# Ten rare experts in 896 slots instead of eight in 512, in a transformer block with a mixture of experts

## The chip, the core and the metric

The kernel runs on one core of one Trainium2 chip. The metric is the device time of one execution in microseconds (us), as the median of several runs. Engines are named as in the profile: PE (TensorE, PEld its weight loads), DVE (VectorE), ACT (ScalarE), POOL (GpSimd) and SP (SyncE, which issues DMAs).

## What is computed

Sixteen batches of 256 tokens with 128 features (4096 tokens) go through causal attention and then through a mixture of 64 experts with 6 chosen for each token:

```python
x = x + ga * attention(layernorm(x) * (1 + ca) + sa)
h = layernorm(x) * (1 + cb) + sb                       # 4096 x 128
scores = sigmoid(h @ gate_w.T) + gate_bias             # 64 experts in 8 groups
group_scores = scores.reshape(T, 8, 8).max(-1)         # the best 4 groups stay
topk_w, topk_i = top_k(scores * mask, 6)
comb = zeros(T, 64).at[topk_i].add(topk_w / (sum(topk_w) + 1e-8))
h_e = silu(x @ eg_w[e].T) * (x @ eu_w[e].T)            # 64 hidden features for each expert
routed = einsum('eti,ehi,te->th', h_e, ed_w, comb)
y = shared + routed                                    # shared: two experts for all tokens
x = x + gb * y
```

The bias has a wide spread, so the choice is uneven. Counted from the reference with its drawn inputs (seed 0), 26 experts are chosen at all. Their tokens, from the fewest: 2, 2, 5, 5, 7, 9, 150, 164, 198, 252, 687, 738, 739, 954, 964, 970, 1224, 1287, 1537, 1713, 1732, 1886, 2078, 2369, 2427, 2477. Running sums at the sixth, eighth, tenth and eleventh: 30, 344, 794, 1481. In the first 2048 tokens alone the ten largest counts are 1260, 1226, 1147, 1000, 985, 863, 855, 756, 624 and 614; the next is 491.

## The kernel before

**Passes.** Tokens are worked in 8 chunks of 512. Attention and routing come first, then a pass for the two shared experts, and then one *pass* for each pair of other experts: both experts' 64 hidden features fill 128 partitions, and every chunk goes through PE gate and up products (three float32r matmuls each, lines 1156 to 1158), ACT silu (L874), POOL `weighted = silu * comb` (L730), DVE `hidden = up * weighted` (L1529), a PE down product and the DVE sum into `acc` (L1541). In an *exact* pass the down product is one float32 product, which the trace shows as two matmuls (L1174). In a *split* pass ACT and DVE make a high and a low half of `hidden` (L891, L1534), and the product is three matmuls (L1165 to L1168). Passes 0 to 3 are exact and pass 4 is split; these five are written out (`STATIC_PASSES`). A loop of every engine follows, with two split passes in each turn; then come the rare experts and two tail passes, both exact.

**Which experts.** An expert is *rare* if it is among the `RARE` least chosen and the running sum of tokens up to it fits `SLOTS`; tokens of rare experts are gathered into slots. All others that are chosen (*often*) need a place in a pass. Passes 0 to 2 must start before the counts are complete, so they take *early* experts: those that have more than `SLOTS` tokens in the first 2048 (`common_early`, threshold `float(SLOTS)`). They take places 0, 1, ...; `base` is the number of early experts but at least `FIRST`, 6, and the other often experts get places from `base` on. A place below `base` without an expert is loaded as a pair's half with coefficients of zero. The number of places sets the loop's turns:

```python
v.tensor_scalar(base[:], count_ps1, float(FIRST), None, ALU.max)
v.tensor_tensor(n_act[:], count_ps2, base[0:1, :], ALU.add)
ranked(v.tensor_scalar(before[:], loop_start[:], n_act[:], None, ALU.is_lt))
link(v.tensor_reduce(n_loops[:], before[:], AX_X, ALU.add))
link(v.tensor_scalar(n_loops[:], n_loops[:], 1.0, None, ALU.max))
```

`loop_start` holds `FIXED`, `FIXED + 4`, `FIXED + 8`, ..., where `FIXED` is twice the number of static and tail passes; `count_ps2` is the number of often experts less the early ones.

**Rare experts.** In the static passes small steps run between chunks: `ranks` on DVE (lines 1766 to 1794), a few matmuls, the slot index, four gathers on POOL (L760, indirect DMAs from the table `tab`), scaling (L1614, L1618) and transposes (L1222, L1227). SP loads the weights of the rare experts (L539, L541) and rows of their coefficients (L550). After the loop the four rare pairs run in turn on 512 slots (L1246, L1247 gate and up, L919, L769, L1633, L1252 down). In the first tail pass the result is transposed back and scaled, and POOL writes it with four scatters (L775), each of which waits for the one before to land. The order on each engine is the order in the code, with the places given by (pass, chunk) pairs such as `GATHER_AT` and `SCATTER_AT`; 7 and 8 stand for the two tail passes.

## Time and profile before

| what | value |
|---|---|
| runs | 319.04, 322.12, 322.87 us; median 322.12 |
| profiled execution | 319.35 us, of which 317.5 us span and 1.85 us around it |
| mean granted TensorE clock | 0.989 of 2.4 GHz |
| busy | PE 286.7 us (90%), DVE 237.7, POOL 188.9, ACT 150.5 |

A group of instructions has a count: L730 stands 72 times, eight for each pass over all tokens, so nine passes ran. The span divides into 120.4 us up to the first of them, nine passes with the rare experts ahead of the last two, and the end.

### The profile page before, as it was taken

The page shows a single profiled execution, that of the slowest core. Times are in us where ns is not written, and L with a number is a line of the kernel's source. Part 1 is how long each engine was busy: PE and PEld are TensorE (multiplying, and loading weights), DVE is VectorE, ACT ScalarE, POOL GpSimd, SP SyncE. Part 2 cuts the span into 40 slices and gives each one's busy share as a digit, 9 for nine tenths or more (in the row PEclk, how much of TensorE's full clock was granted, in tenths as well). Part 3 has the DMA queues.
Part 4 walks back from the last instruction along what each step waited for, and adds up shares of the span by engine and source line. Part 5 has one row for each costly group of instructions (what it writes and reads, how often), then busy time and mean ns, then how long its engine had stood idle before and what let it go on. Part 6 is the DMA issues. An engine that isn't in the chain of part 4 may idle for free.

```text
span 317.5 us, 5376 instructions
## 1 busy us (share of the span) xinstructions
PE 286.7 (90%) x1384; PEld 205.7 (65%) x1384; DVE 237.7 (75%) x775; ACT 150.5 (47%) x340; POOL 188.9 (60%) x204
## 2 busy tenths in 40 slices
PE   8989998679887699999999997989899999997983
PEld 5468887568874476666666564657788736664651
DVE  3758789999889876959759664797999953743664
ACT  1256886687797573223222213445566533322542
POOL 4133556585577965755547458873786944657440
PEclk9999999999999999999999999999999999997997
DMA  5292876678887297936709549694396920660854
GB/s 150 37 312 63 226 216 138 198 179 184 223 224 159 53 212 178 218 61 147 142 14 230 110 107 232 174 231 77 79 212 176 216 34 0 145 130 25 229 168 132
DMA packets 50445, 47.95 MB, mean 151 GB/s; under 512 B 15184, under 2 KB 46064, under 8 KB 48240
## 3 DMA queue, kind: packets, MB, share of 16 engines
q1 hardware_dynamic: 49888, 45.78, 61.1%
q0 software_dynamic: 448, 1.70, 1.7%
q8 instruction: 11, 0.18, 0.3%
q10 hardware_dynamic: 80, 0.13, 0.2%
q14 instruction: 18, 0.15, 0.2%
HBM read 36.32 MB, written 17.58 MB: 170 GB/s over the span
## 4 chain that ended last, share of the span: by engine, by line
PE 39%; DVE 17%; issue 11%; POOL 10%; ACT 7%; DMA 7%; SPq 6%; ACTq 1%; POOLq 1%; DVEq 0%
PE bank L1174 8%; PE bank L1156 7%; PE bank L1158 6%; PE bank L1157 6%; POOL weighted L730 5%; DMA x_all<-x 3%; ACT probs L838 2%; DVE stats L1377 2%; SPq L539 2%; ACT hid_hi L891 1%; SPq L541 1%; DVE hidden L1529 1%; DVE neg_max L1408 1%; PE bank L1102 1%; DVE x_all L1421 1%
## 5 line engine op out<-in xcount | busy, mean ns | idle before, releaser
L730 POOL TENSOR_TENSOR weighted<-silu,comb_b 128x512 f32<-128x512 f32 x72 | 94.7, 1316 | 55.0 <-ACT silu L874 54.6
L874 ACT ACTIVATE silu<-bank 128x512 f32<-128x512 f32 x80 | 47.8, 598 | 86.8 <-PE bank L1158 79.3
L1156 PE MATMUL bank<-h_hi,gu_lo 128*128 128x512 f32 x160 | 82.1, 513 | 0.8 <-ACT silu L874 0.6
L1529 DVE TENSOR_TENSOR hidden<-bank,weighted 128x512 f32<-128x512 f32 x72 | 49.3, 685 | 44.0 <-POOL weighted L730 43.7
L1158 PE MATMUL bank<-h_hi,gu_hi 128*128 128x512 f32 x160 | 63.4, 396 | 0.0
L1157 PE MATMUL bank<-h_lo,gu_hi 128*128 128x512 f32 x160 | 63.2, 395 | 0.0
L1541 DVE TENSOR_TENSOR acc<-bank,acc 128x512 f32<-128x512 f32 x74 | 50.1, 678 | 0.1
L1156 PEld LDWEIGHTS bank<-h_hi,gu_lo 128*128 128x128 f32 x160 | 30.2, 189 | 16.7 <-issue 11.7
L1157 PEld LDWEIGHTS bank<-h_lo,gu_hi 128*128 128x128 f32 x160 | 30.4, 190 | 14.7 <-issue 10.3
L1158 PEld LDWEIGHTS bank<-h_hi,gu_hi 128*128 128x128 f32 x160 | 30.3, 189 | 6.9
L1174 PE MATMUL bank<-hidden,wd_full 128*128 128x512 f32 x64 | 32.9, 595 | 1.6 <-DVE acc L1541 1.6
L644 POOL TENSOR_TENSOR rstd<-var_eps,half_neg 128x4 f32<-128x4 f32 x16 | 17.2, 1075 | 27.4 <-DVE var_eps L1392 27.3
L891 ACT CAST hid_hi<-hidden 128x512 fp32r<-128x512 f32 x24 | 14.9, 622 | 18.5 <-DVE hidden L1529 16.3
L1534 DVE TENSOR_TENSOR hid_lo<-hidden,hid_hi 128x512 fp32r<-128x512 f32 x24 | 19.9, 830 | 4.1 <-ACT hid_hi L891 2.1
L1174 PE MATMUL bank<-hidden,wd_raw 128*128 128x512 f32 x32 | 17.0, 612 | 3.6 <-DVE acc L1541 2.2
L1377 DVE BATCH_NORM_STATS2 stats<-x_all 128x6 f32<-128x128 f32 x64 | 13.8, 277 | 3.9 <-DMA x_all<-x 3.8
L838 ACT ACTIVATE probs<-bank,neg_max 128x128 f32<-128x128 f32 (+1 forms) x32 | 13.1, 422 | 6.6 <-DVE neg_max L1408 6.6
L1174 PEld LDWEIGHTS bank<-hidden,wd_full 128*128 128x128 f32 x64 | 11.8, 189 | 5.0 <-DVE acc L1541 2.6
L811 ACT ACTIVATE xn<-x_all,shift,rstd 128x128 f32<-128x128 f32 x32 | 13.3, 502 | 2.3 <-POOL shift L647 2.3
L801 ACT ACTIVATE hT<-bank,modT 128x256 f32<-128x256 f32 x16 | 8.1, 559 | 12.8 <-PE bank L1045 12.8
L1399 DVE TENSOR_SCALAR xn<-x_all,mean_var,rstd 128x128 f32<-128x128 f32 x32 | 11.0, 405 | 2.4 <-POOL rstd L644 2.4
L652 POOL CAST h_hi<-h2T 128x512 fp32r<-128x512 f32 x8 | 5.1, 634 | 12.3 <-ACT h2T L801 12.3
(257 smaller groups left out, 552.4 us busy)
## 6 DMA issues: line engine op xcount, KB each, us to landing
comb_b<-comb_dram SPq DMA_DIRECT2D x34, 512.0 KB, 7.5
tab<-mod_dram SPq DMA_DIRECT2D x16, 384.0 KB, 7.2
x_all<-x SPq DMA_DIRECT2D x8, 256.0 KB, 6.7
tab<-x_all SPq DMA_DIRECT2D x8, 256.0 KB, 2.8
x_dram<-x_all SPq DMA_DIRECT2D x8, 256.0 KB, 3.4
tab<-xn SPq DMA_DIRECT2D x8, 256.0 KB, 3.5
x_all<-x_dram SPq DMA_DIRECT2D x8, 256.0 KB, 5.0
out<-y_both SPq DMA_DIRECT2D x8, 256.0 KB, 2.3
```

What stands on the lines that cost most here:

```text
L730: nc.gpsimd.tensor_tensor(weighted[c % 2][:], silu[c % 2][:], comb_b[u][:, chunk_cols(c)], ALU.mult).then_inc(weighted_done, 1)
L838: ins = nc.scalar.activation(probs[:, q, w], attn_ps[q][:, w], ACT.Exp, bias=neg_max[:, 2 * q + r:2 * q + r + 1], accum_out=sums[:, 2 * q ...
L874: nc.scalar.activation(silu[c % 2][:], gate_ps[c % 2][:], ACT.Silu).then_inc(silu_done, 1)
L891: nc.scalar.copy(hid_hi[c % 2][:], hidden[c % 2][:]).then_inc(high_done, 1)
L1156: nc.tensor.matmul(dst[:], gu_lo[u][:, half, :], hi, start=True, stop=False)
L1157: nc.tensor.matmul(dst[:], gu_hi[u][:, half, :], lo, start=False, stop=False)
L1158: nc.tensor.matmul(dst[:], gu_hi[u][:, half, :], hi, start=False, stop=True).then_inc(done, 1)
L1174: nc.tensor.matmul(out_ps[c % 2][:], wd[:], hidden[c % 2][:], start=True, stop=True).then_inc(down_mm, 1)
L1377: ins = v.bn_stats(stats[k][:, t, :], x_all[:, TPC * c + t, :])
L1529: v.tensor_tensor(hidden[c % 2][:], up_bank(c, ups)[:], weighted[c % 2][:], ALU.mult).then_inc(hidden_done, 1)
L1534: v.tensor_tensor(hid_lo[c % 2][:], hidden[c % 2][:], hid_hi[c % 2][:], ALU.subtract).then_inc(low_done, 1)
L1541: v.tensor_tensor(a, out_ps[c % 2][:], a, ALU.add).then_inc(acc_done, 1)
```

## The change

Ten rare experts instead of eight, in seven tiles of 128 slots instead of four. The six least chosen are worked on the first 128 slots only (three pairs as one unit of 3 x 128 columns), the other two pairs on all 896 slots, in one unit of 512 and one of 384 columns each: five units. Four passes are static instead of five, and the fourth is exact except for its last two down products. `FIXED` becomes 12. The rank steps 0 to 2 stand in front of pass 0, and all later rare steps stand about one pass earlier. The threshold of `common_early` is `SLOTS` as before, now 896. Some copies share larger tensors, and one product of the slot index (`hot_scaled`) goes from DVE to ACT.

```diff
-STATIC_PASSES, TAIL_PASSES, FIRST = 5, 2, 6
+STATIC_PASSES, TAIL_PASSES, FIRST = 4, 2, 6
 FIXED = 2 * (STATIC_PASSES + TAIL_PASSES)
 MAX_LOOPS = -(-(E + FIRST - FIXED) // 4)
 LIST = FIXED + 4 * MAX_LOOPS
...
-SLOTS = CT
+SLOTS = 7 * P
 SB_ = SLOTS // P
-RARE = 8
-RPAIRS = RARE // 2
+RARE, FEWEST, FEW_SLOTS = 10, 6, P
+RPAIRS, FPAIRS = RARE // 2, FEWEST // 2
 RW = 32
 RH = SLOTS // RW
...
-GATHER_AT = ((3, 2), (3, 6), (3, 7), (4, 0))
-SCATTER_AT = ((ROWS_OUT, 6), (ROWS_OUT, 7), (FINAL, 0), (FINAL, 1))
+EXACT_CHUNKS = NC_ - 2
+GATHER_AT = ((2, 6), (2, 7), (3, 0), (3, 1), (3, 2), (3, 3), (3, 4))
+SCATTER_AT = tuple((ROWS_OUT, c) for c in range(3, NC_)) + ((FINAL, 0), (FINAL, 1))
+RARE_UNITS = ((FPAIRS, 0, CT), (FPAIRS + 1, 0, CT), (0, 0, FPAIRS * P), (FPAIRS, CT, SLOTS - CT), (FPAIRS + 1, CT, SLOTS - CT))
+FEW_UNIT, LOW_UNITS = 2, 3
+ROWS_TOGETHER = CT // P
...
-            def load_pass(q, u, who=None):
+            def load_pass_weights(q, u, who=None):
 
                 who = who or experts_of([lists[0:1, bass.ds(2 * q + k, 1)] for k in range(2)])
                 sp.wait_ge(pair_split, q * NC_)
                 load_weights(who, u)
-                if not isinstance(q, int) or q > 1:
-                    sp.wait_ge(down_mm, q * NC_ + 1)
+                return who
+
+            def load_pass_comb(q, u, who):
+
+                sp.wait_ge(weighted_done, q * NC_)
                 load_combs(who, u)
...
-            def load_rare_weights():
...
+            def load_rare_weights(ranks):
...
             load_pass(3, 0)
-            load_rare_weights()
-            load_pass(4, 1)
+            load_rare_weights(range(FEWEST))
             last = sp.value_load(ends[0:1, 0:1], min_val=STATIC_PASSES + 2, max_val=STATIC_PASSES + 2 * MAX_LOOPS)
             with sp.Fori(STATIC_PASSES, last, 2) as q:
-                load_pass(q, 0)
-                load_pass(q + 1, 1)
+                load_pass(q, 1)
+                load_pass(q + 1, 0)
+            load_rare_weights(range(FEWEST, RARE))
+            who = load_pass_weights(last, 1)
             load_rare_comb()
-            load_pass(last, 0)
-            load_pass(last + 1, 1)
+            load_pass_comb(last, 1, who)
+            load_pass(last + 1, 0)
...
             def scatter(b):
-                pool.wait_ge(rare_y, 1)
+                pool.wait_ge(rare_y, 1 if b < ROWS_TOGETHER else 2)
                 wait(pool, scattered, 16 * b)
...
-                if stage == 0 and c == 6:
+                if stage == 0 and c == 3:
...
-                if stage == 4 and c == 5:
+                if stage == 3 and c == 5:
+                    pe.wait_ge(gathered[0], 16 * ROWS_TOGETHER)
+                    rare_transposes(rare_ps, range(ROWS_TOGETHER), ROW_COMB, E, rare_combT_mm)
+                if stage == 3 and c == 6:
                     pe.wait_ge(rare_h, 1)
-                    for k in range(TPC):
-                        ins = nc.tensor.transpose(rare_ps[:, k * P:(k + 1) * P], rows[k][:, 0:D], ident[:])
-                    ins.then_inc(rareT_mm, 1)
-                if stage == 4 and c == 7:
+                    pe.wait_ge(rare_combT_done, 1)
+                    rare_transposes(rare_ps, range(ROWS_TOGETHER), ROW_XN, D, rareT_mm)
+                if stage == 3 and c == 7:
                     pe.wait_ge(rareT_done, 1)
-                    for k in range(TPC):
-                        ins = nc.tensor.transpose(rare_ps[0:E, k * P:(k + 1) * P], rows[k][:, ROW_COMB:ROW_COMB + E], ident[:])
-                    ins.then_inc(rare_combT_mm, 1)
+                    pe.wait_ge(gathered[1], 16 * (SB_ - ROWS_TOGETHER))
+                    rare_transposes(rare_ps, range(ROWS_TOGETHER, SB_), ROW_COMB, E, rare_combT_mm)
                 if stage == ROWS_OUT and c == 0:
-                    rare_down(RPAIRS - 1)
...
                 if stage == ROWS_OUT and c == 1:
-                    pe.wait_ge(rare_sum_done, 1)
-                    for k in range(TPC):
-                        ins = nc.tensor.transpose(rare_ps[:, k * P:(k + 1) * P], sum_r[:, k * P:(k + 1) * P], ident[:])
+                    pe.wait_ge(rare_sum_done, 2)
+                    for k in range(SB_):
+                        dst, src, n = (rare_ps, sum_r[0], k) if k < ROWS_TOGETHER else (rare_ps2, sum_r[1], k - ROWS_TOGETHER)
+                        ins = nc.tensor.transpose(dst[:, n * P:(n + 1) * P], src[:, n * P:(n + 1) * P], ident[:])
                     ins.then_inc(rare_sum_mm, 1)
...
+                pair, first, n = RARE_UNITS[j]
                 if j == 0:
+                    pe.wait_ge(rare_h, 2)
+                    pe.wait_ge(hidden_done, steps(at, -3))
+                    rare_transposes(rare_ps2, range(ROWS_TOGETHER, SB_), ROW_XN, D, rareT_mm)
                     pe.wait_ge(rare_w_in, 32 * RARE)
                     pe.wait_ge(rareT_done, 1)
+                if j == LOW_UNITS:
+                    pe.wait_ge(rareT_done, 2)
                 if j < 2:
                     pe.wait_ge(hidden_done, steps(at, j - 2))
                 else:
                     pe.wait_ge(rare_hidden, j - 1)
-                nc.tensor.matmul(gate_ps[j % 2][:], gu_r[j][:, 0, :], rareT, start=True, stop=True).then_inc(rare_gate_mm, 1)
-                nc.tensor.matmul(up_ps[j % 2][:], gu_r[j][:, 1, :], rareT, start=True, stop=True).then_inc(rare_up_mm, 1)
+                for half, dst, done in ((0, gate_ps[j % 2], rare_gate_mm), (1, up_ps[j % 2], rare_up_mm)):
+                    if j == FEW_UNIT:
+                        for k in range(FPAIRS):
+                            ins = nc.tensor.matmul(dst[:, k * P:(k + 1) * P], gu_r[k][:, half, :], rareT[:, 0:FEW_SLOTS],
+                                                   start=True, stop=True)
+                    else:
+                        ins = nc.tensor.matmul(dst[:, 0:n], gu_r[pair][:, half, :], rareT[:, first:first + n],
+                                               start=True, stop=True)
+                    ins.then_inc(done, 1)
...
+                if stage == 0 and c < 2:
+                    ranks(3 + c)
+                if stage == 0 and c == 4:
                     dve.wait_ge(code_copied, 1)
...
+                if stage == 1 and c == 0:
+                    lists_known()
+                    dve.wait_ge(code_done, 2)
+                    for n in range(2):
+                        v.tensor_scalar(member[:, NT * n:NT * (n + 1)], member_code[:], 2.0 - n, None,
+                                        ALU.is_equal).then_inc(member_done, 1)
...
-                    ranked(v.tensor_scalar(few[:], rank_e[:], float(RARE), None, ALU.is_le))
+                    ranked(v.tensor_scalar(few[:], rank_e[:], float(FEWEST), float(FEW_SLOTS - SLOTS), ALU.is_le, ALU.mult))
+                    ranked(v.tensor_scalar(tier[:], rank_e[:], float(FEWEST), 1.0, ALU.is_le, ALU.add))
                     after_rank()
-                    ranked(v.scalar_tensor_tensor(out=rare_e[:], in0=cum_e[:], scalar=float(SLOTS), in1=few[:],
+                    ranked(v.scalar_tensor_tensor(out=room[:], in0=few[:], scalar=float(SLOTS), in1=cum_e[:],
+                                                  op0=ALU.add, op1=ALU.is_ge))
+                    after_rank()
+                    ranked(v.scalar_tensor_tensor(out=rare_e[:], in0=rank_e[:], scalar=float(RARE), in1=room[:],
                                                   op0=ALU.is_le, op1=ALU.mult))
...
+            for step in range(3):
+                ranks(step)
+            dve.wait_ge(hidden_done, NC_)
+            dve.wait_ge(acc_done, FP32_STEPS)
+            sums_pass(0, NC_, 0, 2)
+            sums_pass(NC_, NC_, 1)
+            sums_pass(2 * NC_, NC_, 2)
+            sums_pass(3 * NC_, EXACT_CHUNKS, 3)
```

**Order on POOL, from the middle of pass 2 on.** Before, six chunks of `weighted` pass (the last three of pass 2 and the first three of pass 3) ahead of the first gather (`x_all<-tab`):

```order
L730 TENSOR_TENSOR weighted<-silu,comb_b 128x512 x6
L760 DMA x_all<-tab,index 128x704
L730 TENSOR_TENSOR weighted<-silu,comb_b 128x512
L736 TENSOR_TENSOR gu_lo<-gu_raw,gu_hi 128x128
L730 TENSOR_TENSOR weighted<-silu,comb_b 128x512
L738 TENSOR_TENSOR gu_lo<-gu_raw,gu_hi 128x128
L730 TENSOR_TENSOR weighted<-silu,comb_b 128x512
L742 TENSOR_TENSOR wd_lo<-wd_raw,wd_hi 128x128
L730 TENSOR_TENSOR weighted<-silu,comb_b 128x512
L760 DMA x_all<-tab,index 128x704
L730 TENSOR_TENSOR weighted<-silu,comb_b 128x512
L760 DMA x_all<-tab,index 128x704
```

Now, from the chunk after the `gu_lo` split of pass 2 on:

```order
L759 TENSOR_TENSOR weighted<-silu,comb_b 128x512
L771 TENSOR_TENSOR wd_lo<-wd_raw,wd_hi 128x128
L759 TENSOR_TENSOR weighted<-silu,comb_b 128x512
L789 DMA x_all<-tab,index 128x704
L759 TENSOR_TENSOR weighted<-silu,comb_b 128x512
L789 DMA x_all<-tab,index 128x704
L759 TENSOR_TENSOR weighted<-silu,comb_b 128x512
L789 DMA x_all<-tab,index 128x704
L759 TENSOR_TENSOR weighted<-silu,comb_b 128x512
L789 DMA x_all<-tab,index 128x704
L759 TENSOR_TENSOR weighted<-silu,comb_b 128x512
L789 DMA x_all<-tab,index 128x704
```

Gathers stand behind seven chunks in a row, from pass 2's seventh to pass 3's fifth, instead of four in all.

**Order on POOL, first tail pass.** Before, from its seventh chunk on, scatters (`x_dram<-x_all`) stand behind chunks 6 and 7 and behind the last pass's chunks 0 and 1:

```order
L729 REGISTER_ALU
L730 TENSOR_TENSOR weighted<-silu,comb_b 128x512
L775 DMA x_dram<-x_all,index 4224x128
L729 REGISTER_ALU
L730 TENSOR_TENSOR weighted<-silu,comb_b 128x512
L775 DMA x_dram<-x_all,index 4224x128
L725 ISA
L729 REGISTER_ALU
L730 TENSOR_TENSOR weighted<-silu,comb_b 128x512
```

Now the first stands behind chunk 3, between the two `gu_lo` splits:

```order
L759 TENSOR_TENSOR weighted<-silu,comb_b 128x512
L764 REGISTER_ALU
L765 TENSOR_TENSOR gu_lo<-gu_raw,gu_hi 128x128
L805 DMA x_dram<-x_all,index 4224x128
L758 REGISTER_ALU
L759 TENSOR_TENSOR weighted<-silu,comb_b 128x512
L767 TENSOR_TENSOR gu_lo<-gu_raw,gu_hi 128x128
L805 DMA x_dram<-x_all,index 4224x128
L758 REGISTER_ALU
L759 TENSOR_TENSOR weighted<-silu,comb_b 128x512
L805 DMA x_dram<-x_all,index 4224x128
```

Seven scatters stand in this row, up to the last pass's chunk 1.

**Order on SP, behind the loop.** Before, the branch of the loop is followed by the rare coefficient rows (eight of them):

```order
L585 COMPARE_AND_BRANCH
L549 TENSOR_LOAD rare_list
L549 ISA x2
L550 ISA
L550 DMA hT<-rare_dram 64x512
L549 TENSOR_LOAD rare_list
```

Now the branch is followed by the weights of four rare experts (ranks 7 to 10),

```order
L610 COMPARE_AND_BRANCH
L561 TENSOR_LOAD rare_list
L561 ISA x2
L562 ISA
L562 DMA ga_all<-w_gu 128x2x64
L564 ISA
L564 DMA ga_all<-w_down 64x128
```

then the weights of the first tail pass, and only then the coefficient rows:

```order
L528 DMA wd_raw<-w_down 64x128
L528 ISA
L528 DMA wd_raw<-w_down 64x128
L572 TENSOR_LOAD rare_list
L572 ISA x2
L577 ISA
L577 DMA up_sb<-rare_dram 64x128
```

There are ten rows, six of 128 columns and four of 896; the tail pass's own coefficients (`comb_b`) come behind them.

## Rows read from the trace of the kernel before

**Rows 1.** The page: the span, and the groups (busy us, mean ns | idle before).
```profile
span 317.5 us, 5376 instructions
L730 POOL TENSOR_TENSOR weighted<-silu,comb_b 128x512 f32<-128x512 f32 x72 | 94.7, 1316 | 55.0 <-ACT silu L874 54.6
```

**Rows 2.** Stretches: length, busy us of each engine (count), clock, DMA share, GB/s.
```profile
200.16:221.20 21.04, 19.43 (x84) 14.36 (x83) 18.46 (x26) 9.81 (x18) 13.96 (x12) 1.00 0.70 168
221.20:238.09 16.89, 15.81 (x68) 12.30 (x67) 15.10 (x23) 10.57 (x19) 12.89 (x12) 1.00 0.63 136
238.09:254.40 16.31, 16.22 (x69) 12.69 (x69) 15.58 (x26) 9.67 (x18) 12.53 (x11) 1.00 0.85 195
254.40:265.30 10.90, 10.48 (x28) 4.79 (x27) 4.99 (x8) 3.52 (x6) 5.10 (x5) 1.00 0.13 19
```

**Rows 3.** Timeline of DVE: start, us, instruction; the comparison that counts loop turns.
```profile
143.05 0.22 DVE L1804 TENSOR_SCALAR before<-loop_start,n_act 1x14 f32<-1x14 f32 x1
```

**Rows 4.** Timeline of POOL, two neighbouring chunks of an exact pass.
```profile
122.63 1.28 POOL L730 TENSOR_TENSOR weighted<-silu,comb_b 128x512 f32<-128x512 f32 x1 [0.91 <-ACT silu L874]
124.88 1.27 POOL L730 TENSOR_TENSOR weighted<-silu,comb_b 128x512 f32<-128x512 f32 x1 [0.97 <-ACT silu L874]
```

**Rows 5.** Timeline of SP (first and last rare weight) and POOL, around pass 3.
```profile
168.56 0.59 SPq L539 DMA_DIRECT2D ga_all<-w_gu  x1
...
183.30 0.50 SPq L541 DMA_DIRECT2D ga_all<-w_down  x1
```
```profile
191.38 0.45 POOL L736 TENSOR_TENSOR gu_lo<-gu_raw,gu_hi 128x128 fp32r<-128x128 f32 x1 [2.73 <-ACT wd_hi L935]
```

**Rows 6.** Timeline of POOL, the third gather and the chunk ahead of it.
```profile
197.69 1.30 POOL L730 TENSOR_TENSOR weighted<-silu,comb_b 128x512 f32<-128x512 f32 x1
199.15 0.99 POOL L760 DMA_INDIRECT x_all<-tab,index  x1 [0.15 <-issue]
```

**Rows 7.** Timeline of DVE and PE in pass 4: scaling and transposes of rare rows.
```profile
211.36 1.75 DVE L1618 TENSOR_TENSOR x_all<-x_all 128x512 f32<-128x512 f32 x1
```
```profile
213.17 0.66 PE L1222 MATMUL bank<-ident,x_all 128*128 128x128 f32 x4 [1.19 <-DVE x_all L1618]
```

**Rows 8.** Timeline of POOL where the loop is entered.
```profile
217.41 1.28 POOL L730 TENSOR_TENSOR weighted<-silu,comb_b 128x512 f32<-128x512 f32 x1 [0.88 <-ACT silu L874]
221.88 2.99 POOL L730 TENSOR_TENSOR weighted<-silu,comb_b 128x512 f32<-128x512 f32 x2 [3.19 <-ACT silu L874]
```

**Rows 9.** Timeline of DVE in pass 0: the idle ahead of it and a rank step.
```profile
121.90 0.69 DVE L1529 TENSOR_TENSOR hidden<-bank,weighted 128x512 f32<-128x512 f32 x1 [4.28 <-POOL weighted L730]
...
125.14 1.05 DVE L1770 TENSOR_SCALAR wkT_sb<-wqT_sb 128x64 f32<-128x64 f32 x1
```

**Rows 10.** Timeline of PE over the rare pairs: first gate product, the last pair's, and a down product.
```profile
253.14 1.13 PE L1246 MATMUL bank<-xn,ga_all 128*128 128x512 f32 x2
...
261.06 1.02 PE L1246 MATMUL bank<-xn,ga_all 128*128 128x512 f32 x2
...
262.78 1.02 PE L1252 MATMUL bank<-probs,ga_all 128*128 128x512 f32 x2
```

**Rows 11.** Timeline of SP: four rare coefficient rows.
```profile
229.95 4.15 SPq L550 DMA_DIRECT2D hT<-rare_dram  x4
```

**Rows 12.** Timeline of POOL and PE in the two tail passes: three scatters and a PE wait.
```profile
281.12 1.04 POOL L775 DMA_INDIRECT x_dram<-x_all,index  x1 [0.16 <-issue]
...
285.60 1.02 POOL L775 DMA_INDIRECT x_dram<-x_all,index  x1 [2.12 <-DMA x_dram<-x_all,index]
...
288.64 1.01 POOL L775 DMA_INDIRECT x_dram<-x_all,index  x1 [0.71 <-DMA x_dram<-x_all,index]
```
```profile
289.47 1.37 PE L1174 MATMUL bank<-hidden,wd_raw 128*128 128x512 f32 x2 [2.21 <-DVE acc L1541]
```

**Rows 13.** Stretches of the last pass, columns as in Rows 2.
```profile
290.03:293.87 3.84, 3.84 (x11) 2.50 (x9) 1.89 (x3) 1.46 (x3) 2.97 (x3) 0.56 0.10 34
...
294.00:296.00 2.00, 2.00 (x9) 1.35 (x8) 1.29 (x2) 0.83 (x2) 0.26 (x2) 1.00 0.40 112
```

More of the change, by code:

```diff
@@ L925, in activation_pass @@
+            def activation_pass(at, u, exact_chunks=0, after_split=True, then=SPLIT, stage=None):
+                if stage == STATIC_PASSES - 1:
+                    act_e.sem_inc(high_done, steps(at, exact_chunks - 1))
                 for c in range(NC_):
+                    if stage == ROWS_OUT and c < 2:
+                        act_e.wait_ge(rare_weighted, len(RARE_UNITS) - c)
                     silu_step(at, c)
-                    if not exact and (c > 0 or after_split):
+                    if c > exact_chunks or (c == 0 and exact_chunks == 0 and after_split):
@@ L1191, in expert_pass, with rare_transposes @@
                     rare_products(stage, c)
+            def rare_transposes(dst, tiles_of, column, n, done):
+                for k, b in enumerate(tiles_of):
+                    ins = nc.tensor.transpose(dst[0:n, k * P:(k + 1) * P], rows[b][:, column:column + n], ident[:])
+                ins.then_inc(done, 1)
             def rare_products(stage, c):
-                if stage == 0 and c == 6:
+                if stage == 0 and c == 3:
                     pe.wait_ge(rare_cols, 1)
@@ L1826, in _ @@
                 sums_pass(at + NC_)
-            for j in range(RPAIRS):
+            for j in range(len(RARE_UNITS)):
                 rare_hidden_step(j)
-            sums_pass(last, True, ROWS_OUT, 2)
+            sums_pass(last, NC_, ROWS_OUT, 2)
             last = last + NC_
```

302 lines of the change are left out of this document (176 added, 126 removed).

## The prediction

> **What bounds the kernel now.** I read the page first. The span is 317.5 us, and the group of `weighted` stands 72 times [rows 1]. At eight chunks for a pass that is nine passes, with a rare stage ahead of the last two. Then I cut the span by pass. A split pass inside the loop takes 16.31 us, and PE is busy for 16.22 of them [rows 2], so PE sets its pace, 2.04 us for a chunk. In an exact pass two neighbouring chunks stand 2.25 us apart on POOL, which itself sat idle for 0.97 of them [rows 4]: PE again. The rare stage takes 10.90 us with PE busy for 10.48 [rows 2]. So the time is, to a first approximation, the number of passes times 16 to 18 us, and what other engines do matters only where PE has to wait. The first question is therefore not how the new steps are ordered, but how many passes run.
>
> **How many passes.** The loop's turns come from the comparison on DVE at 143.05 [rows 3], which is data dependent and which I work out from the counts. Before: the eight least chosen hold 344 tokens, which fits 512, so 26 - 8 = 18 are often. Ten have over 512 tokens in the first half, so ten are early, `base` is max(10, 6) = 10, and there are 10 + 8 = 18 places. `loop_start` is 14, 18, ...; only 14 is less than 18: one turn, and 5 + 2 + 2 = 9 passes. That is what the trace shows, so the counts are those on the chip.
>
> Now: the sixth running sum is 30, within 128, and the tenth is 794, within 896, so ten are rare and 16 are often. Sixteen fill eight passes. But the threshold for an early expert is now 896, and only five have more than that in the first half (985 is the fifth, 863 the sixth). `base` is max(5, 6) = 6, the other 16 - 5 = 11 get places 6 to 16, and place 5 stays empty. That makes 17 places. `loop_start` is 12, 16, 20; both 12 and 16 are less than 17: two turns, and 4 + 4 + 2 = **ten passes**. One wasted place buys a whole turn. The change gives one pass more, not one less.
>
> **The sum, against the profiled execution of 319.35 us.**
>
> 1. One pass more. The static split pass becomes part of the loop, and a fourth loop pass comes on top: 16.3 us, the pass of 16.31 in [rows 2].
>
> 2. A second turn of the loop. The trace of before never jumps back. The nearest row is the entry into the loop: `weighted` stands 4.47 us apart there (217.41 to 221.88) instead of 2.04 [rows 8], with ACT's issue of a DMA in it. Bounds for a jump back: 0 and 2.4 us. I take 1.0, since the entry also holds the load of the bound and a DMA issue, which are not repeated.
>
> 3. Passes 3 and 4 before, pass 3 now. Out go a wait of POOL of 2.73 us for `wd_hi` [rows 5], behind 16 rare weight DMAs that SP issued from 168.56 to 183.30; now SP has 12 of these there, and its coefficient loads may start as soon as the last `weighted` of two passes before is done. That is worth about 2.3 us. Four gathers go in, now seven. Each takes 0.99 us on POOL, and with the wait of 0.15 and `weighted` of 1.30 a chunk lasts 2.44 instead of 2.25 [rows 6]: 0.2 each, and about 0.7 where a `gu_lo` split stands in the same chunk (two of the seven). Five at 0.2 and two at 0.7 make 2.4, against some 1.9 for the four before, the first of which waited for its index. Eleven transposes instead of eight cost 0.2. The scaling (1.75 us for one instruction) held PE for 1.19 us in pass 4 [rows 7]; now only one chunk lies between scaling and transposes, and PE asks for the last three gathers three chunks after they are issued, so I allow 1.4 more. The three parts (-2.3, +0.7, +1.4) come to about 0. Ends: -3 and +3.
>
> 4. Rank steps in front. DVE sat idle for 4.28 us ahead of its first `hidden` [rows 9]. The moved steps are nine small instructions, the longest 1.05 us [rows 9]; I estimate 3.6 us for all, and they can start only when the last count is there, a little over a microsecond into the idle. So `hidden` starts up to 0.7 us late, which DVE makes up in the next chunks. Behind the steps on DVE is only that `hidden`, for which PE's down product waits. I take 0.3, ends 0 and 0.7. The tiny matmuls that move between passes 0 and 2 are the same in number and cost the same wherever they stand.
>
> 5. The rare stage. Products of 512 columns start 0.86 us apart (261.06 to 262.78, two steps [rows 10]). Before, 11 stood ahead of the tail pass: 9.5 us. Now 6 of 512 columns and 8 of 384 (three of 128 for the unit of six experts), at three quarters: 5.2 + 5.2 = 10.4. With three transposes in front, +1.4 us. Ends: 0.5, and 3 if the smaller units wait for the round trip through ACT, POOL and DVE, as PE has little cover there.
>
> 6. Start of the first tail pass: two copies of the sum instead of one on ACT, seven transposes instead of four, and waits for the last units before `silu` and `weighted`: +1.2 us, ends 0.3 and 2. The scaling of seven tiles on DVE lies beside PE's work.
>
> 7. Scatters. The second one starts 4.48 us after the first and the third 3.04 us after that [rows 12], since each waits for the one before to land, and `weighted` of the next chunk is queued behind it on POOL, DVE's `hidden` behind that, and PE's down product last. A chunk with a scatter takes 3.04 instead of 2.25 us. Three more: 3 x 0.79 = 2.4 us. Ends 1 and 3.5.
>
> 8. The clock. In the trace PE waited 2.21 us ahead of 289.47 [rows 12]; from 290.03 to 293.87 the granted clock was 0.56, so 1.2 GHz for most of it, and from 294 it was 2.4 GHz again [rows 13]. That dip stays; the first scatter now stands in a denser row, so I add 0.7, ends -1 and +4.8 (rivals).
>
> SP behind the loop: eight weight DMAs, then the tail weights, then ten coefficient rows. Four rows took 4.15 us to issue [rows 11], so ten take 10.4; with the weights it is about 22 us behind the coefficient load of the loop's last pass. This load is allowed at the end of the pass two before, so the rows end during the loop's last pass (32.6 us later PE arrives at the rare stage). Hidden: 0. If that cover were gone, the excess would come one to one.
>
> Sum, in the order of the terms: 16.3 + 1.0 + 0 + 0.3 + 1.4 + 1.2 + 2.4 + 0.7 = 23.3 us, 342.7 us. The profiled execution is 2.8 us under the median of the three runs; with half to all of that the median is 344 to 345.5. I say **344 us**, 7% slower.
>
> **The rivals.**
>
> *It does what it says: eight passes.* This needs a sixth expert with over 896 tokens in the first half, or a count of places of 16. For it: 16 often experts do fit eight passes, and the order of instructions is built for that. Against it: 863 is 33 tokens short, rounding cannot move that many, and the same arithmetic gives the nine passes of before. Price: two loop passes and a jump back less, 2 x 16.3 + 1.0 = 33.6 us: 309 us in the profile, 310.5 as a median, with 303 to 317 from the other terms. This ends on the other side, faster by 3.6%. The point from which it decides is 17 places against 16. Chance 0.09.
>
> *Ten passes, and the clock stays low through the scatters.* PE would work at 1.2 GHz for the chunks with scatters. At that clock the chunk from 290.03 to 293.87 took 3.84 us of PE [rows 13] instead of the 3.04 between scatters; six such chunks cost 4.8 us more, of which 0.7 is in the sum: 348. For it: PE idles in every one of seven chunks instead of four. Against it: the clock came back at 294 while chunks with scatters still ran [rows 13]. Chance 0.12.
> The Trainium skill's page "TensorE: Matmul & The Clock Gate", section "The HAM clock gate", says that half rate is the default state and that activity of the array releases it; by that rule a longer row of partly idle chunks would hold the clock down, which is the 348 above. The trace agrees that the clock falls after a gap, and disagrees as far as the scatters behind it did not keep it down.
>
> *Ten passes, and SP or the gathers are late.* The rows of coefficients end after PE has reached the rare stage, or PE waits for the last gathers in pass 3. It would show as a PE wait of 3 to 6 us in one place: 347 to 350. Against it: 32.6 us of cover for 22 us of issues. Chance 0.06.
>
> **How the numbers follow.** Ten passes by the sum 0.71, with clock low 0.12, SP or gathers late 0.06, eight passes 0.09, and 0.02 for something that ends in between. The ends of the terms add to 331 and 359 if all fall on one side; they won't, so the sum's own case is 336 to 350. The range 335 to 352 us holds the three ten-pass cases, about 0.88, and leaves out eight passes. A measurement of this kernel tells 2% from no change, 315.7 and 328.6 here: faster 0.09, within 2% 0.02, slower 0.89.
>
> **What would show it.** `weighted` 80 times in passes and not 64; four loop passes of 16.3 us in a row; the wait of ACT and POOL for `wd_hi` in pass 3 gone; six gaps of about 3 us between scatters after one of 4.5; a dip of the clock in the first tail pass. A count of 64 would make the prediction wrong from the ground, by 34 us; if the count is 80 and the time is off, terms 3, 7 and 8 are the least certain.

## The result, and the profile after

The changed kernel takes **346.54 us** (median of 5, 343.3 to 347.74) against 321.8 us (5 runs) before: a ratio of 1.079, 95% interval 1.076 to 1.083. The forecast was 344 us. The profiled execution, the shortest of the five, took 343.3 us; the sum had said 342.7.

The page of the changed kernel answers the count first, beside [rows 1]: `weighted` stands 80 times, ten passes of eight chunks.

```profile
span 341.5 us, 5843 instructions
...
L759 POOL TENSOR_TENSOR weighted<-silu,comb_b 128x512 f32<-128x512 f32 x80 | 104.0, 1301 | 60.6 <-ACT silu L904 60.2
```

The stretches between first `weighted` of passes, beside [rows 2]: of the changed kernel first (passes 0 to 2, pass 3, the four loop passes, the rare stage, the tail passes up to the last `weighted`), then of the kernel before (passes 0 to 2, pass 3, pass 4, the two loop passes, the rare stage, the tail passes). Columns are length, busy us (count) of PE, PEld, DVE, ACT, POOL, granted clock, DMA share, GB/s.

```profile
120.20:180.40 60.20, 60.03 (x248) 39.22 (x247) 47.09 (x92) 17.52 (x35) 36.65 (x33) 1.00 0.69 151
180.40:208.00 27.60, 22.62 (x79) 14.40 (x77) 13.53 (x23) 7.50 (x15) 16.34 (x16) 0.88 0.73 180
208.00:225.93 17.93, 15.70 (x65) 11.87 (x65) 16.84 (x26) 9.77 (x18) 12.89 (x12) 1.00 0.52 115
225.93:242.83 16.90, 16.90 (x74) 13.46 (x74) 16.17 (x25) 10.20 (x18) 12.58 (x11) 1.00 0.67 137
242.83:259.50 16.67, 16.67 (x73) 13.47 (x72) 15.87 (x25) 10.20 (x18) 12.57 (x11) 1.00 0.76 161
259.50:276.81 17.31, 17.31 (x74) 13.23 (x74) 16.59 (x26) 10.30 (x19) 12.54 (x12) 1.00 0.55 133
276.81:287.99 11.18, 10.17 (x42) 6.08 (x42) 4.62 (x7) 3.62 (x8) 5.54 (x5) 1.00 1.05 207
287.99:330.58 42.59, 39.20 (x152) 25.55 (x150) 25.09 (x40) 14.60 (x28) 27.21 (x24) 1.00 0.36 94
```
```profile
120.44:179.36 58.92, 58.37 (x243) 38.13 (x242) 46.54 (x89) 16.13 (x33) 34.15 (x30) 1.00 0.66 141
179.36:200.16 20.80, 19.16 (x67) 12.16 (x66) 11.66 (x21) 5.18 (x10) 14.67 (x15) 1.00 0.68 152
200.16:221.88 21.72, 20.11 (x86) 14.69 (x84) 18.46 (x26) 10.48 (x20) 13.96 (x12) 1.00 0.68 163
221.88:255.05 33.17, 32.01 (x134) 24.66 (x133) 31.34 (x48) 20.07 (x36) 25.42 (x22) 1.00 0.76 168
255.05:265.30 10.25, 9.83 (x27) 4.79 (x27) 4.34 (x7) 3.01 (x5) 5.10 (x5) 1.00 0.07 12
265.30:306.57 41.27, 39.06 (x147) 26.54 (x146) 23.23 (x37) 14.29 (x27) 24.09 (x22) 0.96 0.49 124
```

Subtracted stretch by stretch, the 24.0 us between the spans lie here: ahead of the first pass -0.2; passes 0 to 2 +1.3 (all of it in passes 0 and 1: 19.36 and 19.77 us, against 18.91 and 18.93); pass 3 and the pass behind it +3.0 (45.53 against 42.52); the rest of the split passes +17.7 (50.88 for three, 33.17 for two; the last is counted up to the first `weighted` of the rare stage in both); the rare stage +0.9; tail and outputs +1.3. One row stands out: pass 3 takes 27.6 us, PE is busy for only 22.6 of them, and its clock is 0.88.

The timeline of PE and DVE in pass 3 of the changed kernel shows the place. PE waits for the first four gathers, DVE for the same.

```profile
196.50 1.06 PE L1242 MATMUL bank<-ident,x_all 128*64 128x128 f32 x4 [4.98 <-DMA x_all<-tab,index]
...
196.48 0.69 DVE L1692 TENSOR_TENSOR x_all<-x_all 128x512 f32<-128x512 f32 x1 [3.29 <-DMA x_all<-tab,index]
```

And in stretches of 2 us, columns as above: PE stands still from 192 to 196, the granted clock falls to 1.2 GHz within that (0.60 of 2.4 GHz as a mean from 194 to 196, then 0.50), and from 202 it is at 2.4 GHz again.

```profile
192.00:194.00 2.00, 0.00 (x0) 0.00 (x0) 1.18 (x2) 0.00 (x0) 1.82 (x3) 1.00 1.02 220
194.00:196.00 2.00, 0.00 (x0) 0.00 (x0) 0.00 (x0) 0.00 (x0) 1.10 (x2) 0.60 0.99 292
196.00:198.00 2.00, 1.50 (x6) 1.30 (x7) 1.52 (x3) 0.41 (x1) 0.00 (x0) 0.50 1.06 332
198.00:200.00 2.00, 2.00 (x6) 1.52 (x6) 0.96 (x2) 0.77 (x2) 0.45 (x1) 0.50 0.28 94
200.00:202.00 2.00, 2.00 (x8) 1.06 (x7) 0.32 (x1) 0.00 (x0) 0.82 (x1) 0.70 0.00 0
202.00:204.00 2.00, 2.00 (x9) 1.29 (x8) 1.07 (x3) 1.69 (x3) 0.57 (x1) 1.00 0.00 0
```

Why are the gathers late? The DMA issues from 170 to 215 us (KB each, median us to landing) say 10.6 us for a gather, where before, from 155 to 205 us, it was 4.2.

```profile
x_all<-tab,index POOLq DMA_INDIRECT x5, 10.6
wmod_sb<-tab,index POOLq DMA_INDIRECT x1, 9.0
routing<-tab,index POOLq DMA_INDIRECT x1, 7.3
```
```profile
x_all<-tab,index POOLq DMA_INDIRECT x4, 4.2
```

One by one, the first gather of the changed kernel, issued at 176.67, still lands in 4.3 us; the three behind it take 7.8, 11.8 and 12.2. Among these gathers SP issues the coefficients of pass 4, four transfers of 512 KB, and from 183.41 the next weights; the DMA share is about 1.0 from 184 to 198. Before, the same kind of load was issued at 188.00, between the first gather (186.08) and the second (196.69).

```profile
179.39 2.44 SPq L534 DMA_DIRECT2D comb_b<-comb_dram  x4
```

My theory: about three quarters of the change in time (17.7 of 24.0 us) is the one pass more, which hangs on the early threshold alone; the loss in pass 3 comes from gathers that now stand beside that coefficient load. Rivals: the loss in pass 3 comes from the seven gathers' own length on POOL, or it is the clock that costs it.

### The profile page after: what moved, and what is told of

Read it like the earlier page. It is cut to its first block, busy times and chain, and to the rows that moved or that the text cites. A ratio compares the mean times of both kernels' runs of the same rounds, so it can differ in the third digit from the quotient of the medians.

```text
span 341.5 us, 5843 instructions
## 1 busy us (share of the span) xinstructions
PE 307.0 (90%) x1485; PEld 222.3 (65%) x1485; DVE 260.5 (76%) x818; ACT 165.0 (48%) x366; POOL 207.8 (61%) x223
## 4 chain that ended last, share of the span: by engine, by line
PE 24%; POOL 20%; DVE 19%; issue 17%; DMA 9%; ACT 8%; POOLq 1%; SPq 0%; DVEq 0%; ACTq 0%
POOL weighted L759 13%; PE bank L1220 5%; DMA x_all<-tab,index 4%; DVE hidden L1604 4%; PE bank L1202 3%; PE bank L1204 3%; PE bank L1203 3%; ACT hid_hi L921 3%; DMA x_all<-x 3%; DMA out<-y_both 2%; ACT probs L868 2%; POOL x_dram L805 2%; DVE stats L1452 2%; DVE neg_max L1483 1%; PE bank L1146 1%
## 5 line engine op out<-in xcount | busy, mean ns | idle before, releaser
L759 POOL TENSOR_TENSOR weighted<-silu,comb_b 128x512 f32<-128x512 f32 x80 | 104.0, 1301 | 60.6 <-ACT silu L904 60.2
L1604 DVE TENSOR_TENSOR hidden<-bank,weighted 128x512 f32<-128x512 f32 x80 | 54.6, 683 | 37.2 <-POOL weighted L759 34.5
L1204 PE MATMUL bank<-h_hi,gu_hi 128*128 128x512 f32 x176 | 70.0, 397 | 0.0
L1203 PE MATMUL bank<-h_lo,gu_hi 128*128 128x512 f32 x176 | 69.8, 397 | 0.0
L1203 PEld LDWEIGHTS bank<-h_lo,gu_hi 128*128 128x128 f32 x176 | 33.5, 190 | 13.8 <-issue 8.6
L1609 DVE TENSOR_TENSOR hid_lo<-hidden,hid_hi 128x512 fp32r<-128x512 f32 x34 | 28.5, 837 | 5.4 <-ACT hid_hi L921 2.7
L921 ACT CAST hid_hi<-hidden 128x512 fp32r<-128x512 f32 x34 | 21.1, 621 | 19.6 <-DVE hidden L1604 18.8
L1211 PE MATMUL bank<-hid_hi,wd_lo 128*128 128x512 f32 x34 | 13.5, 398 | 1.6 <-ACT hid_hi L921 1.6
L841 ACT ACTIVATE xn_both<-x_all,shift,rstd 128x128 f32<-128x128 f32 x32 | 13.3, 502 | 2.3 <-POOL shift L674 2.3
L831 ACT ACTIVATE hT_both<-bank,modT 128x256 f32<-128x256 f32 x16 | 8.1, 558 | 12.8 <-PE bank L1089 12.8
L1214 PE MATMUL bank<-hid_lo,wd_hi 128*128 128x512 f32 x34 | 13.5, 397 | 0.6 <-DVE hid_lo L1609 0.6
```

The lines of the kernel that those rows point to most:

```text
L759: nc.gpsimd.tensor_tensor(weighted[c % 2][:], silu[c % 2][:], comb_b[u][:, chunk_cols(c)], ALU.mult).then_inc(weighted_done, 1)
L921: nc.scalar.copy(hid_hi[c % 2][:], hidden[c % 2][:]).then_inc(high_done, 1)
L1203: nc.tensor.matmul(dst[:], gu_hi[u][:, half, :], lo, start=False, stop=False)
L1204: nc.tensor.matmul(dst[:], gu_hi[u][:, half, :], hi, start=False, stop=True).then_inc(done, 1)
L1604: v.tensor_tensor(hidden[c % 2][:], up_bank(c, ups)[:], weighted[c % 2][:], ALU.mult).then_inc(hidden_done, 1)
L1609: v.tensor_tensor(hid_lo[c % 2][:], hidden[c % 2][:], hid_hi[c % 2][:], ALU.subtract).then_inc(low_done, 1)
```

## Experiments

**The threshold alone.** By the counts, the tenth pass comes from the limit for an early expert. In the changed kernel it is put at 862, just under the sixth count of 863:

```diff
-                v.tensor_scalar(act[:, 0:1], count_f_e[:], float(SLOTS), None, ALU.is_gt).then_inc(act_done, 1)
+                v.tensor_scalar(act[:, 0:1], count_f_e[:], 862.0, None, ALU.is_gt).then_inc(act_done, 1)
```

> The changed kernel with one number different: an expert is early with more than 862 tokens in the first half, instead of more than 896. The theory that one empty place buys a turn of the loop: the sixth expert has 863, so six are early, base is 6, ten others get places 6 to 15, 16 places need one turn, and weighted stands 64 times. Two loop passes of 16.9 and 16.7 us go, so the profiled execution is about 343.3 - 33.6 = 310 us, and the ratio to the kernel before about 0.965. Rival, that ten passes have another cause (more often experts than counted): the count stays at 80 and the time at 343 to 347 us.

Measured: 311.62 us (6 runs, 309.56 to 313.03), ratio 0.971 (0.967 to 0.976) to the kernel before; `weighted` stands 64 times. The one turn of the loop that goes is two passes, so this comparison is worth 34.9 us of the 346.5 (two medians, from different chips), and without it the change would have been faster than the kernel before.

```profile
L759 POOL TENSOR_TENSOR weighted<-silu,comb_b 128x512 f32<-128x512 f32 x64 | 83.2, 1303 | 51.6 <-ACT silu L904 51.2
```

The mirror, in the kernel before: `float(SLOTS)`, 512 there, becomes `896.0` in the same comparison (line 1660 there).

> The kernel before with only the early threshold raised from 512 to 896. By the theory five experts are early, base is 6, thirteen others get places 6 to 18, 19 places need a second turn (18 is less than 19): eleven passes, weighted 88 times, two loop passes more than before, 319.4 + 33.2 = 352 to 353 us in the profile, ratio about 1.10. The difference of the two loop passes also prices the jump back: 32.6 us of passes, and what is above it is the jump. Rival, that the threshold only decides which expert comes early: nine passes and 319 to 323 us.

Measured: 352.78 us (4 runs), ratio 1.098 (1.092 to 1.104); `weighted` stands 88 times, eleven passes. The profiled span is 351.0 against 317.5, 33.5 us for two passes and a jump back, where the prediction's prices make 33.6; the medians (321.34 for the kernel before beside it) are 31.4 us apart. The cause of the pass more is shown from both sides.

```profile
L730 POOL TENSOR_TENSOR weighted<-silu,comb_b 128x512 f32<-128x512 f32 x88 | 115.4, 1312 | 61.6 <-ACT silu L874 61.1
```

**Rank steps in front.** The kernel before, with `ranks(0)` to `ranks(2)` ahead of the first pass's chunks and the other two in chunks 0 and 1:

```diff
-                if stage == 0 and c < 5:
-                    ranks(c)
+                if stage == 0 and c < 2:
+                    ranks(3 + c)
...
+            for step in range(3):
+                ranks(step)
```

> The kernel before with only the rank steps 0 to 2 moved in front of pass 0 and steps 3 and 4 to its first two chunks. My term: 0.3 us more, between 0 and 0.7, since the first hidden starts later by what does not fit into DVE's 4.28 us of idle. Ratio 1.00. Rival: the steps in front delay the first chunks of pass 0 for good, by up to 3.6 us, the whole of them.

Measured: 320.86 us (10 runs), ratio 0.999 (0.996 to 1.002). Nothing that these runs could tell is lost: the interval leaves room for some 0.6 us, so the forecast 0.3 is neither shown nor excluded. In this kernel's trace passes 0 and 1 take 18.91 and 18.93 us, as before. In the changed kernel the first `hidden` on DVE starts at 121.87, against 121.90 in [rows 9].

**Coefficients behind the first four gathers**, on the kernel with 862:

```diff
-                load_pass(q, 1)
+                who = load_pass_weights(q, 1)
+                sp.wait_ge(gathered[0], 16 * ROWS_TOGETHER)
+                load_pass_comb(q, 1, who)
```

> The kernel of the run with threshold 862, and SP waits for the first four gathers to land before it loads the coefficients of pass 4. The theory of contention: the gathers took 10.6 us to land in place of 4.2 because 2 MB of coefficients went in at the same time; without them the first four land in 4 to 5 us, PE's wait of 4.98 us in pass 3 is under 1 us, the granted clock does not fall there, and the kernel is 5 to 8 us faster than the one with threshold 862 alone (302 to 305 us in the profile). Rival one, that seven gathers in a row are slow by themselves: they still take about 10 us, the coefficients come late too, and the time is the same or 1 to 4 us longer. Rival two, that the coefficients then arrive late: the gathers are quick, and the wait turns up at the start of pass 4.

Measured: 312.31 us (6 runs), against 311.62 without the edit: the 5 to 8 us that I had expected did not come. But the DMA issues from 170 to 198 us show the contention: the first five gathers land in 3.7 to 4.6 us (median 4.0), and the last two, which now have the load beside them, in 12.9 and 11.7.

```profile
x_all<-tab,index POOLq DMA_INDIRECT x5, 4.0
wmod_sb<-tab,index POOLq DMA_INDIRECT x1, 12.9
routing<-tab,index POOLq DMA_INDIRECT x1, 11.7
```

PE's wait moved by one step, to the scaling on DVE:

```profile
200.12 1.12 PE L1244 MATMUL bank<-ident,x_all 128*128 128x128 f32 x4 [4.37 <-DVE x_all L1698]
```

The timelines of DVE and POOL show what held that scaling back. Its first instruction took 3.78 us, the second 0.67; POOL had no gap all the while, from a gather at 193.82 to the end of `weighted` at 197.71.

```profile
194.49 3.78 DVE L1694 TENSOR_TENSOR x_all<-x_all 128x512 f32<-128x512 f32 x1
...
199.39 0.67 DVE L1698 TENSOR_TENSOR x_all<-x_all 128x512 f32<-128x512 f32 x1
```
```profile
193.82 0.98 POOL L791 DMA_INDIRECT routing<-tab,index  x1 [0.16 <-issue]
194.83 1.27 POOL L761 TENSOR_TENSOR weighted<-silu,comb_b 128x512 f32<-128x512 f32 x1
196.05 0.45 POOL L773 TENSOR_TENSOR wd_lo<-wd_raw,wd_hi 128x128 fp32r<-128x128 f32 x1
196.46 1.25 POOL L761 TENSOR_TENSOR weighted<-silu,comb_b 128x512 f32<-128x512 f32 x1
```

DVE's instruction ends 0.56 us after POOL's last one, about its own length, as if it got to work when POOL stopped. The DMA share was about 1.0 beside the slow instruction and beside the quick one, so the load is not what told them apart. The Trainium skill's page "Trainium Architecture — The Big Picture", section "What this means for kernel authors", says that DVE and GpSimd share a port pair under an exclusive lock, not a split bandwidth; the trace agrees, with 3.78 us for 0.67 us of work.

**Gathers two at a place**, on the kernel with 862, with the coefficient load where the change has it:

```diff
-GATHER_AT = ((2, 6), (2, 7), (3, 0), (3, 1), (3, 2), (3, 3), (3, 4))
+GATHER_AT = ((2, 6), (2, 6), (2, 7), (2, 7), (3, 0), (3, 0), (3, 1))
```

> The kernel with the limit at 862 (311.6 us), with the seven gathers two at a place (places 6 and 7 of pass 2 and 0 of pass 3, the seventh at place 1) in place of one at each of seven places. The coefficient load of pass 4 stays where it is, at the end of pass 2. Theory A: what makes the gathers late is the load of coefficients beside them; the first four are issued some 4 us earlier, half of them ahead of the load, and the wait of 4.62 us shrinks to 0 to 2 us: 308 to 310 us. Theory B: the wait moves to GpSimd, which now stands 1 us longer per place while TensorE waits for its chunks: 311 to 313 us.

Measured: 309.58 us (4 runs, 306.57 to 310.47), ratio 0.961 (0.954 to 0.968). Gathers still take 10.0 us to land (the median of five; 14.0 and 13.3 for the last two), but they start earlier for their readers, and the first two land ahead of the load, in 4.4 and 4.9 us: the wait of 4.6 us is gone from PE (1.02 is left, for the scaling).

**Both together**: dense gathers, and SP waits for all seven before it loads those coefficients. 

> The kernel with the limit at 862 (311.6 us), with the gathers two at a place as in the other run, and SyncE waiting for all seven before it loads the coefficients of pass 4. Theory A: with no load beside them the gathers land some 4 us after issue, the last about 189 us, and the coefficients some 7 us later, ahead of pass 4 at about 199 us. No wait over 1 us is left in pass 3, its clock stays at 1.00, and the time is 305 to 308 us. Theory B: the coefficients come late for pass 4 or the weights behind them for pass 5: a wait of 2 to 5 us at its first chunk, 309 to 312 us.

Measured: 308.56 us (4 runs), between the 305 to 308 of the one theory and the 309 to 312 of the other. Then again on another chip, with the kernel with 862 beside it:

> The kernel with the limit at 862 once more, as the base for its neighbours on this chip: 310 to 312.5 us (311.6 before). The wait for the first four gathers in pass 3 is 4 to 5 us, and the clock drops to 1.2 GHz behind it in some or all of its profiles.

> The kernel with dense gathers and the coefficients of pass 4 loaded behind them, in more rounds. Against its neighbour with the limit alone: 2 to 4 us less if the 3.1 us of the last comparison hold; if the difference was one of chips and rounds, under 1 us.

312.19 us (6 runs, 309.34 to 313.46) against 309.21 (6 runs, 306.89 to 310.83): 3.0 us less. Gathers land in 4.4 us. The kernel with 862 alone waits 6.81 us ahead of 198.90 and runs at 1.2 GHz behind it; the one with both edits waits nowhere in the pass for more than 1.2 us, and the clock holds.

```profile
198.90 1.06 PE L1242 MATMUL bank<-ident,x_all 128*64 128x128 f32 x4 [6.81 <-DMA x_all<-tab,index]
...
198.00:200.00 2.00, 1.10 (x5) 0.99 (x6) 1.12 (x2) 0.00 (x0) 0.00 (x0) 0.50 0.97 331
```
```profile
199.08 0.66 PE L1246 MATMUL bank<-ident,x_all 128*128 128x128 f32 x4 [1.02 <-DVE x_all L1700]
...
198.00:200.00 2.00, 0.98 (x7) 0.88 (x7) 2.00 (x3) 0.23 (x1) 0.47 (x1) 1.00 1.02 217
```

From the first `weighted` to that of pass 4 it is 89.0 us in the one and 85.2 in the other. Profiles of the first order vary with the length of the wait: 86.6 with a wait of 4.62 us (the first run with 862), 87.8 with 4.98 (the changed kernel), 89.0 with 6.81. Dense gathers give 85.2 in each of four profiles, with and without the moved load; so the earlier start is what counts, and what moving the load adds (308.56 against 309.58) is not told apart here. It is not the seven gathers' own time on POOL either: all seven are issued in each of them.

**The same two edits on the ten-pass kernel.**

> The changed kernel with its ten passes (346.5 us), with the same two edits alone: the gathers two at a place, SyncE waiting for all seven before it loads the coefficients of pass 4. If the waits and the low clock of pass 3 are what the prediction's term for passes 3 and 4 missed (3 us over it), they go here as they do with eight passes: 342.5 to 344.5 us, and the stretch from the first weighted chunk of pass 3 to that of pass 4 is 25.5 to 26.5 us in place of 27.6. If the prefetches of the loop passes behind them make the coefficients late, a wait of 2 to 5 us at pass 4 stands in their place, and the time is 345.5 to 348 us.

Measured: 342.44 us (6 runs, 340.67 to 345.74), ratio 1.070 (1.064 to 1.076) against the change's 1.079 (1.076 to 1.083) in other runs. By the ratios that is 3.1 us less (4.1 by the medians), again. Pass 3 itself takes 22.5 us (184.12 to 206.63) in place of 27.6, and passes 0 to 2 take 62.7 in place of 60.2, since POOL now stands at four gathers within pass 2; 2.6 us are left as a gain. My range of 25.5 to 26.5 for the stretch was wrong, as I had forgotten that half of the gathers moves out of it.

```profile
121.44:184.12 62.68, 61.63 (x253) 39.89 (x251) 47.24 (x92) 18.13 (x36) 38.55 (x35) 1.00 0.68 149
184.12:206.63 22.51, 19.21 (x75) 12.35 (x73) 14.96 (x22) 6.90 (x14) 14.78 (x15) 1.00 0.82 192
```

So the loss in pass 3 is shown to hang on gathers that land too late for PE, and an earlier issue removes it. That the load beside them is what makes them land late is shown by their landing times (3.6 to 4.7 us alone, about 7 to 14 beside it); that moving the load alone saves time is not shown, as it did not.

**The clock by itself.** The kernel with 862, with TensorE kept at work into the wait:

```diff
+                    for _ in range(16):
+                        nc.tensor.transpose(rare_ps[:, 0:P], ident[:], ident[:])
                     pe.wait_ge(gathered[0], 16 * ROWS_TOGETHER)
```

> The kernel with the limit at 862 (311.6 us), with one edit: in pass 3, just ahead of the wait for the first four gathers, TensorE transposes the identity sixteen times (16 x 0.28 = 4.5 us by the row of the same transposes; it waited 4.62 us there). Theory A: the clock at 1.2 GHz behind this wait comes from TensorE's own idle time in it, and costs some 3 us on top of the wait; then the granted clock stays at 1.00 over the stretch and the time is 307.5 to 309.5 us. Theory B: the clock behind the wait is hidden by other waits of the pass (the last three gathers, the weighted chunks of GpSimd), or falls for another reason; then 311 to 313 us. If the transposes outlast the wait, 1 us more.

> The kernel with sixteen transposes of the identity ahead of the wait, in more rounds. Its profile before had no stretch below 1.00 in pass 3 and began pass 4 1.45 us earlier, measured from the first weighted chunk (85.11 against 86.56 us). Theory A, the dip behind the wait costs what the profile shows: 1 to 2 us under its neighbour with the limit alone. Theory B, the dip costs nothing that the end sees, or comes as often in other places: the same within 0.7 us.

Measured: 311.48 us (4 runs, 307.18 to 314.17), then 311.46 (6 runs) beside 312.19. Inconclusive: the first four runs spread over 7 us, and the second median is within 0.8 us of its neighbour. The sixteen transposes take 1.91 us in a row, not 4.5, since back to back each costs 0.12. In the first profile PE then waits 2.75 us and the clock holds; in the second it waits 3.70, and from 202 to 204 the clock is 0.50 all the same.

```profile
191.71 1.91 PE L1273 MATMUL bank<-ident 128*128 128x128 f32 x16
...
196.37 0.63 PE L1242 MATMUL bank<-ident,x_all 128*64 128x128 f32 x4 [2.75 <-DMA x_all<-tab,index]
```
```profile
199.70 0.63 PE L1242 MATMUL bank<-ident,x_all 128*64 128x128 f32 x4 [3.70 <-DMA x_all<-tab,index]
```

From the first `weighted` to that of pass 4 it is 85.1 us in the first and 87.7 in the second. Of these 2.6 us the wait explains 0.95, which leaves some 1.7 at most for the dip, an estimate from two single executions; the medians don't tell the edit from none. How the 3 us divide into wait and low clock stays open.

**Four scatters in place of seven**, in the changed kernel; three tiles of rare outcomes are left out of the result.

```diff
-SCATTER_AT = tuple((ROWS_OUT, c) for c in range(3, NC_)) + ((FINAL, 0), (FINAL, 1))
+SCATTER_AT = ((ROWS_OUT, 3), (ROWS_OUT, 4), (ROWS_OUT, 5), (ROWS_OUT, 6))
```

> The changed kernel (346.5 us) with four scatters, at places 3 to 6 of the first tail pass, in place of seven; SyncE waits for four. Three of the seven tiles of rare outcomes are left out of the result. The prediction priced three more scatters at 2.4 us (0.79 each). If that price holds: 343.7 to 344.6 us. If a scatter costs nothing that TensorE's end sees: 346 to 347 us. If the chain of seven holds the end as well (the reload waits for the last of them): under 343 us.

Measured: 341.07 us (4 runs, 340.0 to 342.91), ratio 1.064 (1.057 to 1.071), in other runs than the changed kernel, with intervals 0.005 apart. That is under the 343.7 to 344.6 us that the price of 2.4 us gave, and would fit the third case, that the chain of seven holds the end as well. In the profiles the stretch in question, first to last `weighted` of the tail passes, is 39.99 us (287.76 to 327.75) against 42.59: 2.6 us for three scatters. What follows it is 10.45 us against 10.92, but it was 10.93 in the kernel before with four scatters too, so the trace does not bear the third case out. The rest of the difference in the medians is not accounted for.

## Why the prediction held, and where its terms did not

The total was right: 343.3 profiled for 342.7, 346.5 as a median for 344. Pass 3 cost some 3 us more than its term and the tail some 3 us less, and a loss in passes 0 and 1 had no term at all. These errors cancel by luck, so the total looks better than its parts. (The ends of the terms, added up, give 333 and 355 us in the profile, 335 and 358 as a median, and not the 331 and 359 of the text.)

*Passes.* Ten, as worked out from the counts: shown by the count of `weighted` and by both threshold kernels. Terms 1 and 2 said 17.3 us, measured 17.7. The jump back: two chunks on either side of it start 2.25 us apart on POOL instead of 2.1, so some 0.2 us and not 1.0; the loop passes themselves take 16.7 to 17.3 instead of 16.31 (17.3 is the last one, up to the first rare `weighted`; so measured, the last one before is 16.96).

```profile
240.58 1.29 POOL L759 TENSOR_TENSOR weighted<-silu,comb_b 128x512 f32<-128x512 f32 x1 [0.68 <-ACT silu L904]
242.83 1.30 POOL L759 TENSOR_TENSOR weighted<-silu,comb_b 128x512 f32<-128x512 f32 x1 [0.96 <-ACT silu L904]
```

*Term 3 failed.* It set passes 3 and 4 before against pass 3 now at 0, with ends of -3 and +3; they cost 3.0 us more, at its upper end. The wait for `wd_hi` went, as said. But the step "its coefficient loads may start as soon as the last `weighted` of two passes before is done" was booked as a gain only. It puts 2 MB of load beside the gathers, whose landing went from 4.2 to 10.6 us; I had allowed 1.4 us for lateness, and that at the last three gathers, while the first four were late. Some 2.6 us came back, from passes 0 to 4, when the gathers were issued earlier. This is the rival "SP or the gathers are late", at 0.06 much too low: its wait of 3 to 6 us in one place is the 4.98 us in pass 3. Its total of 347 to 350 did not come, since the tail was cheaper than the sum had it. SP's coefficient rows for the rare stage were in time, as said: no unit waits for a DMA there.

*Passes 0 and 1 had no term.* They cost 1.3 us more together, with PE busy all through them, and the same in the profiles of the later orders. The changed kernel puts index products there that stood later before; the prediction held that the small matmuls cost the same wherever they stand. Which of them costs it was not isolated, but the rank steps in front do not.

*Term 4*, 0.3: the first `hidden` is not late, and alone the edit is within 0.6 us of nothing.

*Term 5*, 1.4: measured 0.9, within its ends.

*Terms 6 to 8*, together 4.3: tail and outputs cost 1.3. Term 7 held (2.4 for three scatters, 2.6 measured). Term 6 was 0.7 instead of 1.2 (the fourth chunk of the tail starts 8.36 us after the first, and 7.64 before). Term 8 had the wrong sign. The timeline of POOL answers [rows 12]: no first gap of 4.5 us.

```profile
298.21 1.04 POOL L805 DMA_INDIRECT x_dram<-x_all,index  x1 [0.16 <-issue]
...
301.28 1.03 POOL L805 DMA_INDIRECT x_dram<-x_all,index  x1 [0.22 <-issue]
...
304.32 1.01 POOL L805 DMA_INDIRECT x_dram<-x_all,index  x1 [0.70 <-DMA x_dram<-x_all,index]
```

Starts are 3.07 us apart there, then 3.03 to 3.04, all seven alike; before it was 4.48 first. That is 1.4 us less, and the PE wait of 2.21 us and the dip to 0.56 of [rows 13] are gone with it: 2.6 and 0.7 less 1.4 make 1.9, and the tail cost 1.3, which leaves some 0.6 us for them. The landing of the first scatter shows why, before (from 280.5 to 284 us, with a DMA share of 0.82 from 281 to 283) and after (297 to 301, 0.10):

```profile
x_dram<-x_all,index POOLq DMA_INDIRECT x1, 3.7
...
281.00:283.00 2.00, 2.00 (x8) 1.30 (x8) 1.29 (x2) 0.60 (x1) 1.85 (x2) 1.00 0.82 174
```
```profile
x_dram<-x_all,index POOLq DMA_INDIRECT x1, 2.3
...
298.00:300.00 2.00, 2.00 (x9) 1.30 (x8) 2.00 (x3) 0.52 (x1) 1.81 (x3) 1.00 0.10 33
```

The first scatter now stands at an earlier chunk, away from a load. It would be the same thing as in pass 3, seen from the other side; but no kernel moved that scatter alone, so this is argued and not shown.

*The rival of a clock that stays low through the scatters* did not come: from 298 to 304 it is 1.00. The dip is in pass 3 instead.

## What to carry to other kernels

Where a table decides how many turns a loop makes, work the table out with the actual counts before looking at the order of instructions: here one empty place was worth 34.9 us of loss, and everything else in the change together a gain of 8 to 10. A transfer that may start earlier is a gain for its reader and a price for whatever small transfers stand beside it; write both down. With the limit at 862 and the gathers two at a place, with the load behind them, the change's idea gives 309 us, ratio 0.966 (0.961 to 0.970) to the kernel before, instead of 1.079. The number 862 is fitted to these inputs: an expert with more than `SLOTS` tokens in the first half can never fit the slots, so the old limit keeps an early expert from ever being rare as well, and a lower one gives up that guarantee.
